# Ranking one step sooner and a shorter distance from a tile's list to its gathers, in a two-layer graph kernel

## The chip, the cores and the metric

The kernel runs on one core of one Trainium2 chip. The metric is the device time of one execution in microseconds (us). A core has five engines with instruction queues of their own: TensorE (PE, with its weight loads PEld), VectorE (DVE), ScalarE (ACT), GpSimd (POOL) and SyncE (SP), which here only issues DMAs. Each queue runs in order; between queues there are only semaphores.

## The reference

Two graph layers over 8 batches of 2048 nodes with 256 features. Layer 0 finds for each node its first 25 neighbours, gathers their normalised features and takes the maximum; layer 1 is an attention with 4 heads over the adjacency matrix.

```python
h = relu(layernorm(x))
# layer 0: A is adj != 0, S = 25
vals, idx = top_k(where(mask, -arange(N), -inf), 25)     # the first 25 neighbours
feats = where(valid, h[idx], -inf); agg = feats.max(axis=2)
agg = where(degree <= 25, maximum(agg, 0), agg)
x = x + relu(concat([h, agg]) @ W0 + b0)
# layer 1, on g = relu(layernorm(x)); adj is used again
hp = g @ W1                                              # per head
w = leaky_relu(mask * (e_src + e_dst)); att = softmax(where(mask, w, -1e9))
out = relu(att @ hp + bias) + hp; layernorm over the head, gamma, beta
x = x + out
```

## The kernel before

All is cut into tiles of 128 rows: 16 tiles a batch (NT), 128 in all (NB). Each engine runs the same outer loop over steps j, written out by hand, and inside a step over 16 places s (`for j in STEPS`, `for s in range(NT)`). What is done in a step follows from fixed distances between the stages. GpSimd alone has no steps: its loop (L578) runs over tiles, and waits place it.

- Mask stage, tile j + 1: SyncE loads two halves of the adjacency tile (`load_adj`, L404), ScalarE makes a mask (L1158), PE turns it, ScalarE copies it out, SyncE stores it (`store_mask`, L427). In step j VectorE finds tile j's neighbour list (`first_neighbours`, L600, s = 0 to 4) into `stage`. Meanwhile the table of normalised rows is made, two pieces a step up to step 31 (`load_x0`, `store_table`).
- Ranking, once a batch: rows are sorted by their number of neighbours, so that the tiles of the sorted order need only SLOTS = 25 to 11 gathers each (ORDER alternates long and short ones: 25, 11, 23, 12, 21, 13, 20, 14, 19, 14, 18, 15, 18, 16, 17, 16 gathers). `row_ranks` (L658) runs on VectorE at s = 0, 9 and 10 and on PE at 4 and 7, with a copy on ScalarE at 5, in step 16b + 16 (`batch_at(j, NT)`). Its result `ranku` is announced by `rank_ok`. `whole_checks` (L917) stands at the end of step 16b + 15.
- Lists: GpSimd scatters 16 pieces of `stage` to `idxs_d` in memory (`scatter_lists`, L543), for batch 0 ahead of all else, for the others 8 after each of the tiles 11 and 12 of the batch before. SyncE loads the sorted lists of tile k two steps ahead (`load_lists`, L410, step k + LAG - 2, s = 6), and for the first tile of a batch waits for all 16 scatters (`lists_out`).
- Gathers, tile k = j - LAG: `columns` (L626) turns the list into row numbers a step sooner. GpSimd issues the tile's own rows (`gather_own`), the scatter of the finished rows of tile k - 3 (`scatter_row`), and three groups of gathers (`gather_group`, L562), one DMA for each of its 11 to 25 neighbours. Each group has one buffer: it waits for `red_ok`, VectorE's reduction of the same group of the tile before. `take_max` (L686) is at s = 4 and 5, 9 and 10, 14 and 15 of step k + LAG + 1.
- Dense part of layer 0, tile j - DENSE, with DENSE = LAG + 2.
- Units of layer 1, 16 for each batch, unit j - EDGES: 16 tile pairs each, with `srcb` loaded by SyncE (`load_src`, L444, s = 9 of the step before), `rb` on ScalarE three places ahead, `gt` on VectorE (L816), products on PE. EDGES = NT + LAG + 4. The factors and values of a batch are made at FACTORS and VALUES = NT + LAG + 3.

With LAG = 21 the steps run from -1 to 170: no gathers before step 21, the first unit in step 41, the last mask in step 126, the last gathers in step 148, the last unit in step 168.

Of the kernel before, what the change touches and what calls it, by code (L numbers as in the profile page):

```python
# [57 lines left out]
D, DR = 6, 4  # L58
NX = N // (2 * P) * B
AHEAD, BEHIND = 3, 2  # L60
LAG = NT + 5
DENSE = LAG + 2
FACTORS = VALUES = NT + LAG + 3
EDGES = FACTORS + 1
# [50 lines left out]
def graph_layers(nc, x, adj, w0, b0, w1, a_src, a_dst, bias1, gamma1, beta1, c_ident, c_bits, c_base, c_bit, c_ofs, c_own, c_levels, c_room, c_below, out):  # L115
    with ExitStack() as ctx:
# [209 lines left out]
        def batch_at(j, offset):  # L326

            b, rest = divmod(j - offset, NT)
            return b if rest == 0 and 0 <= b < B else None
# [49 lines left out]
        def whole_run(block):  # L379
# [158 lines left out]
            @block.gpsimd  # L538
            def _(pool):
                def at(ap):  # L540
                    return bass.IndirectOffsetOnAxis(ap=ap, axis=0)

                def scatter_lists(b, k):  # L543
                    if k == 0:
                        pool.wait_ge(rank_ok, b + 1)
                    pool.indirect_dma_start(out=idxs_d[0:(b + 1) * N], out_offset=at(ranku[b % 2][:, k:k + 1]),  # L546
                                            in_=stage[b % 2][:, k, :], in_offset=None).then_inc(lists_out, 16)

                def scatter_row(k):
                    b = k // NT  # L550
                    pool.wait_ge(hp_ok, 2 * (k + 1))
                    pool.indirect_dma_start(out=rows_d[0:(b + 1) * ROWS], out_offset=at(sidx[k % 6][:, S:IDW]),  # L552
                                            in_=row[k % 2][:], in_offset=None).then_inc(rows_out[k % 2], 16)

                def gather_own(k):
                    pool.wait_ge(sidx_in[k % 6], (k // 6 + 1) * 16)
                    free(pool, x1_ok, k - 2)
                    pool.indirect_dma_start(out=hx[k % 3][:].rearrange("p i c -> p (i c)"), out_offset=None,
                                            in_=table[0:(k // NT + 1) * ROWS], in_offset=at(sidx[k % 6][:, S:IDW]))\
                        .then_inc(hx_in[k % 3], 16)  # L560

                def gather_group(k, g):  # L562

                    free(pool, red_ok, 2 * ((k - 1) * NR + g + 1) if k else 0)
                    if g == 0:
                        pool.wait_ge(gidx_ok, k + 1)
                    first = gathered_before(k, g)
                    for i in range(group_size(k, g)):
                        pool.indirect_dma_start(out=gath[g][:, i, :], out_offset=None, in_=table_h[0:2 * (k // NT + 1) * ROWS],  # L569
                                                in_offset=at(gidx[k % 3][:, first + i:first + i + 1])).then_inc(g_in[g], 16)  # L570

                def gathered_before(k, g):
                    return sum(group_size(k, i) for i in range(g))

                pool.wait_ge(zero_out, 32)
                for k in range(NT):
                    scatter_lists(0, k)
                for k in range(NB):  # L578
                    if k % NT == 0:
                        wait_table(pool, k // NT)  # L580
                    gather_own(k)
                    if k >= 3:
                        scatter_row(k - 3)
                    for g in range(NR):
                        gather_group(k, g)
                    b, i = divmod(k + LAG - NT, NT)
                    if i < 2 and 0 < b < B:
                        for n in range(8 * i, 8 * i + 8):
                            scatter_lists(b, n)
                for k in range(NB - 3, NB):  # L590
                    scatter_row(k)

            @block.vector
            def _(dve):
# [63 lines left out]
                def row_ranks(b, piece):  # L658
                    if piece == 0:

                        dve.wait_ge(idx_ok, (b + 1) * NT)
                        dve.wait_ge(mask_ok, 2 * (b + 1) * NT)
                        v.tensor_scalar(stage[b % 2][:, :, S], own[:], float(b * ROWS), None, ALU.add)
                        halves_of = chk[b % 2][:, 0, :].rearrange("p (k f) -> p k f", f=2)
                        link(v.tensor_tensor(rank[:], halves_of[:, :, 0], halves_of[:, :, 1], ALU.add))
                        link(v.tensor_scalar(rank[:], rank[:], -float(N), 0.125, ALU.add, ALU.mult))
                        link(v.tensor_scalar(rank[:], rank[:], float(S), None, ALU.min))
                        v.tensor_tensor(onehot[:], over(rank[:], 1, [P, IDW, NT]), over(levels[:], 2, [P, IDW, NT]),
                                        ALU.is_equal).then_inc(onehot_ok, 1)
                    elif piece == 1:  # L670

                        dve.wait_ge(rank_ps, b + 1)
                        v.tensor_tensor(srt, onehot[:], cps[:, 0:IDW * NT].rearrange("p (c k) -> p c k", k=NT), ALU.mult)\
                         .then_inc(rank_used, 1)
                        dve.wait_ge(rank_used, b + 1)
                        link(v.tensor_reduce(rank[:], srt.rearrange("p c k -> p k c"), AX_X, ALU.add))
                        v.tensor_scalar(ranku[b % 2][:], rank[:], float(b * N), None, ALU.add).then_inc(rank_ok, 1)  # L677
                    else:

                        link(v.tensor_tensor(srt2, onehot[:], over(room[:], 2, [P, IDW, NT]), ALU.mult))  # L680
                        link(v.tensor_reduce(deg[:], srt2.rearrange("p c k -> p k c"), AX_X, ALU.add))
                        link(v.tensor_tensor(deg[:], rank[:], deg[:], ALU.is_lt))
                        link(v.tensor_reduce(gtmp[:, 0:1], deg[:], AX_X, ALU.min))
                        link(v.tensor_tensor(good[:, 1:2], good[:, 1:2], gtmp[:, 0:1], ALU.min))
# [246 lines left out]
                for j in STEPS:  # L931
                    i = j + 1
                    for s in range(NT):
# [31 lines left out]
                            take_max(k, *MAXES[s])  # L965
                        if k is not None and s in (11, 15):
                            whole_max(k, s // 15)
                        b = batch_at(j, NT)
                        if b is not None and s in (0, 9, 10):
                            row_ranks(b, (0, 9, 10).index(s))  # L970
                        b = batch_at(j, FACTORS)
# [9 lines left out]
            def _(pe):  # L981
# [42 lines left out]
                def turn_h1(k):  # L1024
                    pe.wait_ge(h1_ok, k + 1)
                    b = batch_at(k + DENSE, FACTORS)
                    if b is not None:

                        pe.wait_ge(exp_in, 2 * b + 1)
                        pe.wait_ge(eT_ok, b + 1)  # L1030
                    b = batch_at(k + DENSE, NT)
                    if b is not None:

                        pe.wait_ge(rank_used, b + 1)
                    for i in range(2):
                        ins = turn(cps[:, i * P:(i + 1) * P], h1[:, i * P:(i + 1) * P], ident[:])
                    ins.then_inc(h1T_ps, 1)
# [21 lines left out]
                def row_ranks(b, piece):  # L1059
                    w = IDW * NT // 4  # L1060
                    chunk = [onehot[:].rearrange("p c k -> p (c k)")[:, i * w:(i + 1) * w] for i in range(4)]
                    if piece == 0:

                        pe.wait_ge(onehot_ok, b + 1)
                        free(pe, hT_ok, b * NT + NT - DENSE + 1)
                        for i in range(4):
                            ins = mm(cps[0:w, i * P:(i + 1) * P], chunk[i], onesb[:], start=True, stop=True)
                        ins.then_inc(tot_ps, 1)
                    else:

                        pe.wait_ge(tot_ok, b + 1)
                        for i in range(4):
                            o = cps[:, i * w:(i + 1) * w]
                            mm(o, below[:], chunk[i], start=True, stop=False)
                            for n in range(i):
                                mm(o, totb[0:w, n, :], onesb[0:w, 0:w], start=False, stop=False)
                            ins = mm(o, totb[0:w, i, :], below[0:w, 0:w], start=False, stop=True)
                        ins.then_inc(rank_ps, 1)
# [37 lines left out]
                for j in STEPS:  # L1116
                    i = j + 1
                    for s in range(NT):
                        k = tile_at(j - DENSE)
                        if s == 1 and k is not None:  # L1120
                            turn_activations(k)
                        b = batch_at(j, NT)
                        if b is not None and s in (4, 7):
                            row_ranks(b, s // 7)
                        b = batch_at(j, FACTORS)
# [24 lines left out]
            def _(act):  # L1150
# [120 lines left out]
                for j in STEPS:  # L1271
                    i = j + 1
                    for s in range(NT):
# [10 lines left out]
                        u0, u1, u2 = (unit_at(j - EDGES - d) for d in range(3))  # L1284
                        if s == 0 and tile_at(j - DENSE - 1) is not None:
                            projected_out(j - DENSE - 1)
                        if s == 5 and batch_at(j, NT) is not None:
                            totals_out(batch_at(j, NT))
                        if s in (3, 7) and tile_at(i) is not None:
                            make_mask(i, s // 7)  # L1290
                        if s == 3 and tile_at(j - DENSE) is not None:
# [354 lines left out]
```

## Time and profile before

| | |
|---|---|
| median of 3 runs | 4323.76 us (4322.08 to 4329.93) |
| profiled execution, device time | 4333.21 us |
| its span, first to last instruction | 4331.5 us |
| mean granted TensorE clock | 0.90 of full |
| busy | PE 74%, DVE 82%, ACT 67%, POOL 60% |
| DMA | 788 MB, 182 GB/s |

The profile is one execution. The busy share of an engine is over the whole span; the stages have different limits. A row of the timeline gives start, duration and, in brackets, how long the engine was idle before and what ended that. An instruction that issues a DMA is shown by its time on the engine, not by the DMA's. Adjacent like instructions are merged in it (x2 and so on).

### The profile page before, as it was taken

How to read it: one execution, taken by the hardware profiler on the slowest of the kernel's cores; microseconds unless marked ns; L12 is line 12 of the kernel's file. 1: busy time of each engine (PE TensorE's matmuls, PEld its weight loads, DVE VectorE, ACT ScalarE, POOL GpSimd, SP SyncE). 2: the span in 40 equal slices, each digit the busy share in tenths (PEclk: the TensorE clock that was granted, in tenths of full speed). 3: DMA queues.
4: the chain of work that ended last, by engine and by line, in shares of the span. 5: the costliest groups of instructions: out<-in, count | busy, mean ns of one | idle time of the engine just before them, and what ended most of it. 6: DMA issues, size and time to landing. Idle time of an engine off the chain costs nothing. (4 is left out here: it accounts for less than half of the span.)

```text
span 4331.5 us, 139338 instructions
## 1 busy us (share of the span) xinstructions
PE 3214.6 (74%) x55988; PEld 2942.7 (68%) x55988; DVE 3568.3 (82%) x9639; ACT 2922.5 (67%) x6970; POOL 2586.8 (60%) x2564
## 2 busy tenths in 40 slices
PE   1113433399878888798869987898879886998897
PEld 1112322398768877688758876888778776888897
DVE  4457765899898989898999989898989788886666
ACT  4544422478777877787778777787778666777675
POOL 0016777667766777577756775677757776772000
PEclk9998555699988999799979998999989997999899
DMA  6668865666665767575656666666756455553221
GB/s 204 223 209 257 262 188 184 189 194 211 201 188 180 222 188 218 165 225 178 218 170 209 204 203 180 184 216 194 220 169 198 135 156 150 150 163 97 67 79 29
DMA packets 365760, 788.21 MB, mean 182 GB/s; under 512 B 95137, under 2 KB 180786, under 8 KB 365106
## 3 DMA queue, kind: packets, MB, share of 16 engines
q1 hardware_dynamic: 236082, 424.25, 31.0%
q0 software_dynamic: 129024, 354.98, 27.2%
q8 instruction: 442, 7.24, 0.7%
q14 instruction: 212, 1.74, 0.1%
HBM read 625.23 MB, written 153.76 MB: 180 GB/s over the span
## 5 line engine op out<-in xcount | busy, mean ns | idle before, releaser
L569 POOL DMA_INDIRECT gath<-table,gidx x2176 | 2194.0, 1008 | 936.4 <-issue 637.0
L1248 ACT ACTIVATE rb<-srcb,kd 128x512 bf16<-128x512 f32 x2048 | 1422.9, 717 | 596.4 <-DVE gt L816 577.9
L1092 PE MATMUL acc<-val,gt 128*128 128x130 bf16 x24576 | 1672.4, 226 | 102.6 <-DVE gt L816 84.6
L1092 PEld LDWEIGHTS acc<-val,gt 128*128 128x128 bf16 x24576 | 1528.7, 100 | 176.5 <-DVE gt L816 107.3
L694 DVE TENSOR_REDUCE part<-gath 128x128 f32<-128x768 f32 (+6 forms) x768 | 1073.5, 1400 | 244.0 <-DMA gath<-table,gidx 243.4
L816 DVE TENSOR_TENSOR gt<-rb,maskq 128x512 bf16<-128x512 bf16 x2048 | 839.8, 418 | 195.6 <-PE acc L1092 172.7
L1108 PE MATMUL macc<-val,maskq 128*128 128x65 bf16 x24576 | 858.6, 195 | 60.6 <-issue 48.4
L1108 PEld LDWEIGHTS macc<-val,maskq 128*128 128x128 bf16 x24576 | 822.3, 99 | 67.3 <-issue 64.6
L1001 PE MATMUL tps<-identb,mask_h 128*128 128x128 bf16 x2048 | 193.6, 250 | 385.8 <-ACT mask_h L1164 385.5
L1001 PEld LDWEIGHTS tps<-identb,mask_h 128*128 128x128 bf16 x2048 | 146.9, 112 | 421.4 <-ACT mask_h L1164 401.0
L1174 ACT ACTIVATE mT<-tps,minus 128x1024 bf16<-128x1024 bf16 x256 | 282.0, 1102 | 88.6 <-PE tps L1001 88.6
L546 POOL DMA_INDIRECT idxs_d<-stage,ranku x128 | 133.6, 1044 | 310.1 <-DVE ranku L677 271.4
L1011 PE MATMUL kps<-w_sb,hT 128*128 128x256 f32 x1024 | 296.5, 440 | 8.0 <-ACT hT L1156 8.0
L1164 ACT ACTIVATE mask_h<-adj_h,minus 128x1024 bf16<-128x1024 int32 x256 | 290.9, 1136 | 0.0
L1234 ACT CAST val<-flat 128x520 bf16<-128x520 f32 x256 | 155.7, 618 | 135.9 <-DVE flat L802 118.6
L1011 PEld LDWEIGHTS kps<-w_sb,hT 128*128 128x128 f32 x1024 | 214.3, 220 | 41.7 <-ACT hT L1156 10.0
L1044 PE MATMUL cps<-r,hT 128*128 128x264 f32 x512 | 172.7, 466 | 90.4 <-ACT hT L1188 90.3
L617 DVE MAX8 k<-key 128x8 f32<-128x256 f32 x512 | 215.7, 421 | 3.4
L1044 PEld LDWEIGHTS cps<-r,hT 128*128 128x128 f32 x512 | 100.6, 219 | 125.6 <-ACT hT L1188 113.1
L735 DVE BATCH_NORM_STATS2 st<-outq 128x6 f32<-128x256 f32 x128 | 48.2, 418 | 155.3 <-DMA outq<-x 155.3
L1259 ACT ACTIVATE graw<-f,negm 128x64 f32<-128x64 f32 x512 | 170.3, 336 | 8.1 <-DVE negm L862 8.1
L552 POOL DMA_INDIRECT rows_d<-row,sidx x128 | 129.9, 1015 | 67.2 <-issue 38.4
(158 smaller groups left out, 3695.0 us busy)
## 6 DMA issues: line engine op xcount, KB each, us to landing
adj_h<-adj SPq DMA_DIRECT2D x256, 512.0 KB
maskT_d<-mT SPq DMA_DIRECT2D x128, 512.0 KB
maskq<-maskT_d SPq DMA_DIRECT2D x128, 512.0 KB
gath<-table,gidx POOLq DMA_INDIRECT x2176
table<-outq SPq DMA_DIRECT2D x64, 512.0 KB, 6.5
srcb<-src_d SPq DMA_DIRECT2D x128, 256.0 KB
hpl<-rows_d SPq DMA_DIRECT2D x128, 130.0 KB
hq<-rows_d SPq DMA_DIRECT2D x32, 520.0 KB
```

The source lines that it names most:

```text
L569: pool.indirect_dma_start(out=gath[g][:, i, :], out_offset=None, in_=table_h[0:2 * (k // NT + 1) * ROWS], in_offset=at(gidx[k % 3][:, firs ...
L617: top.done(v.max(eight, key[:]))
L694: v.tensor_reduce(part[:, g, c], gath[g][:, 0:n, c].rearrange("p s c -> p c s"), AX_X, ALU.max)\
L816: v.tensor_tensor(gt[n % D][:].rearrange("p (t r) -> p t r", t=Q), rb[n % DR][:].rearrange("p (t r) -> p t r", t=Q), maskq[q % 2][:, :, jt ...
L1001: ins = turn(tps[:, i * P:(i + 1) * P], mask_h[hf][:, i * P:(i + 1) * P], identb[:])
L1011: mm(o, hT[:, i, :], w0_sb[:, i, :], start=(i == 0), stop=False)
L1044: ins = mm(cps[:, 0:W1N], h1T[:, i, :], r1[:, i, :], start=(i == 0), stop=(i == 1))
L1092: ins = mm(o, gt[n % D][:, t * P:(t + 1) * P], val[:, jt * H + h, part, :], start=(jt == 0 and part == 0 and t % 2 == 0), stop=(jt == NT - ...
L1108: ins = mm(macc[:, t * w:(t + 1) * w], maskq[q % 2][:, t, jt, :], val[:, jt * H + h, part, E + 1:V], start=(t == 0 and jt == 0 and part == ...
L1164: a.activation(mask_h[hf][:], adj_h[hf][:], ACT.Square, bias=minus1[:, 0:1], scale=4.0, accum_out=chk[k // NT % 2][:, 0, m % (2 * NT):m % ...
L1174: a.activation(mT[k % 2][:, hf * (NT // 2):(hf + 1) * (NT // 2), :].rearrange("p t r -> p (t r)"), tps[:], ACT.Sign, bias=minus1[:, 0:1], ...
L1248: a.activation(rb[n % DR][:], srcb[h % 2][:], ACT.Relu, bias=kd[b % 2][:, jt, h:h + 1], scale=BIG).then_inc(relu_ok, 1)
```

## The change

`LAG` goes from NT + 5 to NT + 3, and with it DENSE, FACTORS, VALUES and EDGES; the loop has two steps fewer. A new constant RANKS = NT - 1 puts the ranking of batch b at step 16b + 15. The list scatters of a later batch no longer follow a tile's three groups but stand behind each of them (3, 3 and 2), and they belong to the tiles 12 and 13 of the batch before. VectorE no longer waits for the last list of the batch ahead of the ranking; GpSimd waits for it ahead of the first scatter.

```diff
-LAG = NT + 5
+LAG, RANKS = NT + 3, NT - 1
                     if k == 0:
                         pool.wait_ge(rank_ok, b + 1)
+                        pool.wait_ge(idx_ok, (b + 1) * NT)
...
+                    b, i = divmod(k + LAG - RANKS, NT)
                     for g in range(NR):
                         gather_group(k, g)
-                    b, i = divmod(k + LAG - NT, NT)
-                    if i < 2 and 0 < b < B:
-                        for n in range(8 * i, 8 * i + 8):
-                            scatter_lists(b, n)
+                        if i < 2 and 0 < b < B:
+                            for n in range(8 * i + 3 * g, 8 * i + min(3 * g + 3, 8)):
+                                scatter_lists(b, n)
...
                     if piece == 0:
-                        dve.wait_ge(idx_ok, (b + 1) * NT)
                         dve.wait_ge(mask_ok, 2 * (b + 1) * NT)
...
-                        b = batch_at(j, NT)
+                        b = batch_at(j, RANKS)
                         if b is not None and s in (0, 9, 10):
                             row_ranks(b, (0, 9, 10).index(s))
...
-                    b = batch_at(k + DENSE, NT)
+                    b = batch_at(k + DENSE, RANKS)
                     if b is not None:
                         pe.wait_ge(rank_used, b + 1)
...
-                        free(pe, hT_ok, b * NT + NT - DENSE + 1)
+                        free(pe, hT_ok, b * NT + RANKS - DENSE + 1)
```

The places of `row_ranks` on PE and of `totals_out` on ScalarE change from NT to RANKS in the same way.

## Rows read from the trace of the kernel before

**Rows 1.** The page, part 1: busy us, share of the span, instructions.

```profile
PE 3214.6 (74%) x55988; PEld 2942.7 (68%) x55988; DVE 3568.3 (82%) x9639; ACT 2922.5 (67%) x6970; POOL 2586.8 (60%) x2564
```

**Rows 2.** Windows: stretch, length; busy us (x) of PE, PEld, DVE, ACT, POOL; clock, DMA.

```profile
577.00:827.00 250.00, 90.29 (x489) 61.43 (x487) 165.49 (x383) 73.50 (x146) 190.00 (x198) 0.58 0.59 178
1517.00:1679.00 162.00, 141.00 (x2616) 130.44 (x2616) 143.60 (x393) 124.85 (x311) 124.53 (x124) 0.99 0.66 208
```

**Rows 3.** Waits of SyncE's queue, 27 to 260 us: in total, times, longest.

```profile
SPq L483 <- DMA table<-outq: 179.7, 32, 7.3
```

**Rows 4.** Timeline of DVE: tile 18's and tile 20's first key, starts of their steps.

```profile
290.46 0.42 DVE L605 SCALAR_TENSOR_TENSOR key<-kps,base 128x256 f32<-128x256 f32 x1
...
319.86 0.42 DVE L605 SCALAR_TENSOR_TENSOR key<-kps,base 128x256 f32<-128x256 f32 x1
```

**Rows 5.** Timeline of SP and POOL: first list load, first gather.

```profile
310.65 0.47 SPq L417 DMA_DIRECT2D sidx<-idxs_d  x1
...
332.53 0.96 POOL L569 DMA_INDIRECT gath<-table,gidx  x1 [14.68 <-DVE gidx L655]
```

**Rows 6.** Timeline of POOL, around the list scatters of batch 3.

```profile
1509.78 1.05 POOL L569 DMA_INDIRECT gath<-table,gidx  x1 [3.05 <-DVE part L694]
...
1516.83 1.01 POOL L569 DMA_INDIRECT gath<-table,gidx  x1 [0.81 <-DVE part L694]
...
1523.14 1.19 POOL L546 DMA_INDIRECT idxs_d<-stage,ranku  x1 [0.30 <-issue]
...
1560.37 1.47 POOL L546 DMA_INDIRECT idxs_d<-stage,ranku  x1 [0.30 <-issue]
```

**Rows 7.** Timeline of DVE: reductions of gathered groups in the same stretch.

```profile
1526.80 1.26 DVE L694 TENSOR_REDUCE part<-gath 128x128 f32<-128x640 f32 x1
...
1532.57 1.26 DVE L694 TENSOR_REDUCE part<-gath 128x128 f32<-128x640 f32 x1
...
1566.45 1.49 DVE L694 TENSOR_REDUCE part<-gath 128x128 f32<-128x768 f32 x1 [4.76 <-DMA gath<-table,gidx]
...
1681.97 2.09 DVE L694 TENSOR_REDUCE part<-gath 128x128 f32<-128x1152 f32 x1 [5.62 <-DMA gath<-table,gidx]
```

**Rows 8.** Timeline of DVE: whole_checks, ranking pieces, what follows each.

```profile
1485.36 0.17 DVE L921 TENSOR_TENSOR deg<-chk 128x16 f32<-128x16 f32 x1
...
1488.23 0.19 DVE L663 TENSOR_SCALAR stage<-own 128x16 uint32<-128x16 f32 x1
...
1489.44 0.42 DVE L816 TENSOR_TENSOR gt<-rb,maskq 128x512 bf16<-128x512 bf16 x1
...
1506.06 0.57 DVE L673 TENSOR_TENSOR flat<-onehot,cps 128x416 f32<-128x416 bf16 x1
...
1507.66 0.42 DVE L816 TENSOR_TENSOR gt<-rb,maskq 128x512 bf16<-128x512 bf16 x1
...
1509.42 0.58 DVE L680 TENSOR_TENSOR flat<-onehot,room 128x416 f32<-128x416 bf16 x1
...
1511.54 0.43 DVE L816 TENSOR_TENSOR gt<-rb,maskq 128x512 bf16<-128x512 bf16 x1
```

**Rows 9.** Timeline of DVE: starts of steps 64, 65, 128 and 129.

```profile
1486.98 0.42 DVE L816 TENSOR_TENSOR gt<-rb,maskq 128x512 bf16<-128x512 bf16 x1
...
1516.93 0.42 DVE L816 TENSOR_TENSOR gt<-rb,maskq 128x512 bf16<-128x512 bf16 x1
...
3349.06 0.42 DVE L816 TENSOR_TENSOR gt<-rb,maskq 128x512 bf16<-128x512 bf16 x1
...
3376.06 0.42 DVE L816 TENSOR_TENSOR gt<-rb,maskq 128x512 bf16<-128x512 bf16 x1
```

**Rows 10.** Timeline of SP and ACT: list load, srcb's load, the unit's first read.

```profile
1575.98 0.38 SPq L417 DMA_DIRECT2D sidx<-idxs_d  x1
...
1588.85 0.48 SPq L450 DMA_DIRECT2D srcb<-src_d  x1
...
1595.67 0.73 ACT L1248 ACTIVATE rb<-srcb,kd 128x512 bf16<-128x512 f32 x1
```

More of the change, by code:

```diff
@@ L1121, in _ @@
                             turn_activations(k)
-                        b = batch_at(j, NT)
+                        b = batch_at(j, RANKS)
                         if b is not None and s in (4, 7):
@@ L1286, in _ @@
                             projected_out(j - DENSE - 1)
-                        if s == 5 and batch_at(j, NT) is not None:
-                            totals_out(batch_at(j, NT))
+                        if s == 5 and batch_at(j, RANKS) is not None:
+                            totals_out(batch_at(j, RANKS))
                         if s in (3, 7) and tile_at(i) is not None:
```

## The prediction

> **What bounds the kernel now.** I number everything by steps, the kernel's own outer loop (172 of them). Only their number and the wait that ends each kind of step matter here, so I read the trace by steps and not by busy shares: VectorE is busy 82% of the span and GpSimd 60% [rows 1], yet GpSimd's share hides that it issues without a break for long stretches. In 577 to 827 us it runs 198 instructions in 250 us, in 1517 to 1679 us 124 in 162 us [rows 2]: 1.26 and 1.31 us for one, of which 0.30 is the issue gap seen ahead of nearly each [rows 6]. There are four kinds of stretch.
>
> Steps 0 to 20, no gathers: no engine is the bound. SyncE's queue waits 179.7 of 233 us for the landing of stored table rows before it may load the next ones, 32 times [rows 3]. A step lasts (319.86 - 290.46) / 2 = 14.7 us [rows 4].
>
> Steps 21 to 40, gathers but no units of layer 1: mostly GpSimd's issue (the 198 in 250 us), VectorE waiting for it.
>
> Steps 41 to 147: VectorE and GpSimd take turns, in a pattern that repeats every 16 steps. Read GpSimd at 1509.78 and 1516.83: it waits 3.05 and 0.81 us for VectorE's reductions [rows 6]. After that it issues without a stop up to the last group of tile 0 of the next batch, and VectorE waits for that group 5.62 us at 1681.97 [rows 7]. So over these some 165 us GpSimd's queue sets the time; outside of them VectorE does. Stalls of VectorE inside the stretch (4.76 us at 1566.45) cost nothing by themselves.
>
> Steps 149 on: units only, untouched.
>
> **The change part by part.** LAG falls by two, and with it DENSE, FACTORS, VALUES and EDGES. The distance from a tile's gathers to its unit stays; what falls is the distance from its mask and list to its gathers. So the loop has 170 steps, and the gather and unit work stands where it stood relative to each other, with the mask stage and the ranking two and one steps later against it. I write "old time" for the place of that work in the trace of before.
>
> (1) Two steps of the first kind go. First gather: now list load at 310.65, first gather at 332.53 [rows 5], in steps 19 and 20; they come in steps 17 and 18, 29.4 us sooner [rows 4]. The 16 scatters of batch 0 have room: from the rank, at s = 9 of step 15, to the list load, at s = 6 of step 17, are 29 places or 29/16 x 14.7 = 26.6 us, and they take 16 x 1.26 = 20.2. Gain **29.4**. The table work of two steps moves under gathers; there GpSimd's issue covers it (a tile has 17 gathers on average and 3 more DMAs, 20 x 1.26 = 25.2 us, more than 14.7). If it doesn't, the 29.4 goes back (rival C).
>
> (2) Ranking and whole_checks move in VectorE's order, against the gathers, from the step in which tile 11 is gathered to tile 12's. Their VectorE time is 1.62 (1485.36 to 1486.98) + 1.21 (1488.23 to 1489.44) + 1.60 (1506.06 to 1507.66) + 2.12 (1509.42 to 1511.54) = 6.55 us [rows 8]. Now it lies ahead of the reductions on which GpSimd waits at 1509.78 and 1516.83. The two waits, less the issue gap 3.26 us, go, so tile 11's gathers end at 1522.84 (0.30 before the scatter at 1523.14) - 3.26 = 1519.6, and with own and row (2.6) GpSimd is ready for tile 12's first group at 1522.2. That group needs tile 11's first reduction, which ends now at 1526.80 + 1.26 = 1528.06 [rows 7] and then 6.55 - 1.21 = 5.34 sooner (the first ranking piece now precedes it): 1522.7. Today's 1522.84 with own and row is 1525.4. Gain 2.7 us for each batch whose stretch begins in this way.
>
> (3) The scatters come as 3, 3 and 2 between groups, twice. Their number is the same. The first scatter behind a gather took 1.19 and 1.47 us [rows 6] where the mean instruction takes 1.31 - 0.30 = 1.01: 0.2 to 0.5 for a change of kind, I take 0.35, in the middle. Four more such changes for each batch: 1.4 us loss. So batches 2 to 6 win 2.7 - 1.4 = 1.3 each, **6.5**; batch 1 lies in a stretch without idle time on GpSimd and loses **1.4**.
>
> (4) The waits for rank_ok and idx_ok. GpSimd comes to them after tile 12's first group of 6, at 1522.7 + 6 x 1.31 = 1530.6. The rank is out at: second group's first reduction at 1532.57 [rows 7] - 5.34 = 1527.2, + 1.26, + 1.60 = 1530.1. Cost 0, margin 0.5 us; VectorE did not idle before the product with PE's sums at 1506.06 [rows 8], so PE isn't the late one. Behind the wait stand 8 scatters and 12 gathers of tile 12. Bounds: 0 to 2 us a batch. idx_ok is satisfied half a step sooner.
>
> (5) The mask stage now runs two steps further into the tail. A step of the same gathers cost 1516.93 - 1486.98 = 29.95 us with mask and lists and 3376.06 - 3349.06 = 27.00 without [rows 9]: 2.95 each, 5.9 for two, ahead of batch 7's stretch. There tile 11's reduction then ends 5.34 sooner and 5.9 later; the gain of (2) turns into 5.9 - 2.7 = 3.2 loss, with (3) **4.6**.
>
> (6) SyncE's queue. Lists of batch b are loaded in the same old step as now, but the last scatter, now issued before tile 13's gathers, comes after them: in the stretch above at 1522.7 + 28 x 1.31 (tile 12 with 8 scatters, own and row) + 24 x 1.31 (tile 13 with its 8) = 1590.8. SyncE stands at the list load from about 1571 (now 1575.98 [rows 10]; the step begins some 5 us sooner as 4.76 of stall goes [rows 7]). Held some 20 us plus the landing. A bound for that is 6.4 us, from the end of the last gather at 1560.07 (0.30 before the scatter at 1560.37 [rows 6]) to the reduction at 1566.45 [rows 7]. Behind it wait the second half of the next adjacency tile (wanted a step later) and srcb of the next unit, now issued at 1588.85 and read by ScalarE at 1595.67 [rows 10], so landed within 6.8 us. It would come at 1593 to 1604. VectorE wants the unit's first rb behind the reductions of tile 13's third group, issued by 1588.2: at 1591 (two of 1.49 [rows 7]) to 1598 (with the 6.4): stall 0 to 10 us, plus some 1.5 for the row squares behind it on ScalarE. Cover: VectorE has 5.62 us of waiting left at 1681.97, and about 3 more as its stall at 1566.45 shrinks more than GpSimd's schedule moves. Cost 0, bound 4 us for each of batches 2 to 6.
>
> The Trainium skill (Perfetto Trace Analysis, DMA Instruction, SWDGE) says that the profiler ends a GpSimd DMA when the last descriptor is made, not when data has moved. The 6.4 us above agree. The skill's fit (DMA: Bandwidth & Descriptors, Anatomy of one DMA) would put a 13 KB scatter's landing at an estimated 2.0 us and (6) at its low end; the sum would stay the same.
>
> Sum: -29.4 - 6.5 + 1.4 + 4.6 = **-29.9 us**. The profiled execution (span 4331.5, time 4333.2) would become 4303.3; it lies 9.4 over the median, from which I count: 4323.8 - 29.9 = **4294**.
>
> **The rivals.** A, slower: SyncE's hold of (6) is not covered. ScalarE's queue is in order, and with rb stand the squares, h1T and row copies; if all of the 20 + 6 us reach VectorE beyond 8.6 of cover, it loses 17 us in each of batches 2 to 6: 4294 + 85 = 4379. It decides from 30 / 5 = 6 us uncovered a batch (then 4324). For: the order of the queue is certain. Against: all that is held is wanted half a step to a step later, and GpSimd sets that stretch.
> B, no change: rank_ok comes late since the margin is 0.5 us. GpSimd's stop adds to its chain one for one; 4 us in six batches is 24: 4318. Against: PE's sums were ready ahead of VectorE.
> C, no change: the fill is set by the table's round trips, and the two steps' share is given back under gathers: 29.4 back, 4323. Against: the 25.2 us of GpSimd a tile, over the 14.7 that the round trips need.
> D, larger gain: changes of kind cost nothing, and batch 7 loses nothing: -29.4 - 13.5 = 4281 or a little less.
>
> **How the numbers follow.** Forecast 0.68 (4285 to 4312), D 0.10, A 0.09 (half of it near no change), B 0.05, C 0.05, others slower 0.03. 0.2%, about what a measurement can tell, is 8.6 us: faster below 4315. Faster 0.78, same 0.15, slower 0.07. The range takes in D and the upper bounds of (4) and (6): 20 + 5 over the forecast. 4276 to 4319.
>
> **What would show it.** First gather at about 303 us; first unit 28 to 32 us sooner. GpSimd without waits between tile 11's groups; a wait ahead of the scatter under 1 us. SyncE's list loads right behind the last scatter, ScalarE waiting for srcb once a batch, and VectorE still waiting at tile 0's last group: if that wait is gone, A has begun. Wrong: a first gather not sooner by 25 us or more, or batches 2 to 6 longer than before by over 2 us.

## The result

The changed kernel takes **4302.8 us** (median of 4 runs, 4295.7 to 4303.7) against 4323.5 (median of 4, 4322.1 to 4329.9): ratio **0.9945, 95% interval 0.9933 to 0.9957**, some 21 us faster. The forecast was 4294, the range 4276 to 4319.

| | before | after |
|---|---|---|
| median | 4323.5 us | 4302.8 us |
| profiled execution, time | 4333.2 | 4303.3 |
| its span | 4331.5 | 4301.7 |
| first gather starts at | 332.5 | 303.3 |
| first unit's first edge at | 826.8 | 799.7 |

The two spans differ by 29.8 us, which is the forecast's 29.9 almost to the digit, and is luck: the profiled execution of before lay 9 us over its median, that of after on it.

The page of after, part 1, and its waits (who waited for whom: total, times, longest):

```profile
PE 3207.4 (75%) x55988; PEld 2941.4 (68%) x55988; DVE 3567.9 (83%) x9639; ACT 2921.6 (68%) x6970; POOL 2589.4 (60%) x2564
```

```profile
POOL gath L570 <- DVE part L694: 284.4, 83, 14.7
...
DVE part L694 <- DMA gath<-table,gidx: 183.8, 54, 10.1
ACT rb L1248 <- DMA srcb<-src_d: 83.7, 11, 13.7
DVE gt L816 <- ACT rb L1248: 44.3, 58, 5.3
```

```profile
SPq L417 <- DMA idxs_d<-stage,ranku: 161.0, 7, 29.6
```

Busy times are as before [rows 1]. New is the last row: SyncE waits at its list load for the scatters, 7 times and 161 us in all. Two waits have grown: ScalarE's for srcb (6.6 us in all before, 83.7 now) and VectorE's for ScalarE's rb (17.4 and 44.3).

The fill, POOL's timeline of after, answers to [rows 5]: 29.2 us sooner.

```profile
303.31 0.96 POOL L570 DMA_INDIRECT gath<-table,gidx  x1 [14.97 <-DVE gidx L656]
```

The stretch of batch 3 that [rows 6] show, now POOL's timeline of after: tile 12's first group waits 2.26 us for VectorE, the waits of 3.05 and 0.81 us are gone, and the first scatter follows its group without a wait for the rank.

```profile
1499.32 1.10 POOL L570 DMA_INDIRECT gath<-table,gidx  x1 [2.26 <-DVE part L694]
...
1507.85 1.41 POOL L547 DMA_INDIRECT idxs_d<-stage,ranku  x1 [0.30 <-issue]
1509.57 0.97 POOL L547 DMA_INDIRECT idxs_d<-stage,ranku  x1 [0.30 <-issue]
...
1566.59 0.97 POOL L547 DMA_INDIRECT idxs_d<-stage,ranku  x1 [0.30 <-issue]
```

And SyncE's hold with what hangs on it, timelines of SP, ACT and DVE of after, answering to [rows 10] and [rows 7]: the last scatter ends at 1567.6 (row above), the list load goes out at 1568.76 where SyncE had come to it at 1548.5, srcb behind it; ScalarE reads srcb after 13.17 us of waiting, VectorE waits 4.67 for the first rb.

```profile
1548.07 0.33 SPq L407 DMA_DIRECT2D adj_h<-adj  x1
1568.76 0.33 SPq L417 DMA_DIRECT2D sidx<-idxs_d  x1
1569.14 0.43 SPq L407 DMA_DIRECT2D adj_h<-adj  x1
1569.62 0.43 SPq L450 DMA_DIRECT2D srcb<-src_d  x1
```

```profile
1575.35 0.72 ACT L1248 ACTIVATE rb<-srcb,kd 128x512 bf16<-128x512 f32 x1 [13.17 <-DMA srcb<-src_d]
```

```profile
1576.16 0.42 DVE L816 TENSOR_TENSOR gt<-rb,maskq 128x512 bf16<-128x512 bf16 x1 [4.67 <-ACT rb L1248]
```

### The profile page after: what moved, and what is told of

Read it like the earlier page. It is cut to its first block and busy times, and to the rows that moved or that the text cites. A ratio compares the mean times of both kernels' runs of the same rounds, so it can differ in the third digit from the quotient of the medians.

```text
span 4301.7 us, 139344 instructions
## 1 busy us (share of the span) xinstructions
PE 3207.4 (75%) x55988; PEld 2941.4 (68%) x55988; DVE 3567.9 (83%) x9639; ACT 2921.6 (68%) x6970; POOL 2589.4 (60%) x2564
```

## The experiments

Twelve kernels ran. For all of them I read three numbers from the timelines, besides the first gather: *stretch*, from the start of tile 10's gathers to the start of the next batch's tile 0 (mean of the four that end in batches 3 to 6); *landing*, from the end of the issue of tile 0's last gather to the start of its reduction on VectorE (mean of batches 2 to 6); *period*, 16 steps from the first VectorE product of one batch's unit 14 to that of the next (mean of the first four). Ratios are to runs of before on the same chip in the same job. Single profiled executions of one kernel differ by 1 to 2 us in a period.

| kernel | median us | ratio (95%) | first gather | stretch | landing | period |
|---|---|---|---|---|---|---|
| before | 4323.5 | 1 | 332.5 | 172.0 | 3.3 | 465.6 |
| before_again | 4318.5 | one run | 331.8 | 171.3 | 3.1 | 463.4 |
| lag21 | 4316.5 | 0.9977 (0.9967 to 0.9986) | 332.5 | 166.3 | 4.7 | 461.6 |
| lag20 | 4295.8 | 0.9928 (0.9913 to 0.9942) | 317.5 | 167.9 | 3.2 | 460.4 |
| the change | 4302.8 | 0.9945 (0.9933 to 0.9957) | 303.3 | 168.6 | 6.1 | 463.5 |
| after_again | 4301.8 | 0.9940 (0.9925 to 0.9955) | 304.1 | 168.9 | 5.6 | 464.1 |
| blocks | 4301.2 | 0.9941 (0.9927 to 0.9955) | 303.4 | 169.0 | 5.6 | 463.0 |
| burst_late | 4293.9 | 0.9930 (0.9916 to 0.9943) | 299.3 | 168.2 | 6.4 | 464.1 |
| list_late | 4288.9 | 0.9914 (0.9901 to 0.9928) | 304.3 | 169.7 | 3.4 | 462.2 |
| dve_late | 4292.4 | 0.9925 (0.9913 to 0.9938) | 303.9 | 169.1 | 2.7 | 461.9 |
| dve_later | 4310.7 | 0.9976 (0.9964 to 0.9988) | 306.5 | 168.2 | 6.1 | 463.5 |
| later_tile | 4452.1 | 1.0291 (1.0275 to 1.0307) | 303.6 | | 6.5 | 490.4 |
| lag18 | 4283.8 | 0.9903 (0.9889 to 0.9918) | 295.4 | 166.9 | 6.0 | 462.3 |
| lag18_late | 4264.2 | 0.9864 (0.9849 to 0.9879) | 289.3 | 167.3 | 3.4 | 459.7 |

**before_again**: the kernel before, a second profile.

> The kernel before once more, for a second profile. The first profiled execution lay 9 us over the median. If that was chance, this one gives about 4324 us and the stretches of 16 steps between tile 14 of batches 3, 4 and 5 differ from the 466 to 467 us of the first profile by 1 us or more somewhere; if the profiler itself costs 9 us, it gives 4333 again.

Time 4318.5, span 4316.9: the 9 us were chance. The four periods from tile 14's first gather to the next batch's, batches 1 to 5, were 463.6, 467.1, 466.4 and 466.0 in the first profile and 463.8, 463.9, 464.0 and 461.9 in this one, so nothing under some 2 us a period is read out of a single profile below.

**lag20** and **lag21**: how much of the gain is fill?

```diff
-LAG, RANKS = NT + 3, NT - 1
+LAG, RANKS = NT + 4, NT - 1      # lag20; lag21: NT + 5
```

> The change with LAG = NT + 4 instead of NT + 3: one step of the fill is given back, the ranking stays at 16b + 15, the scatters stand between the groups of tiles 11 and 12 (where they were blocks before), so the last scatter lies ahead of SyncE's list load and SyncE is not held. Theory of the fill (two steps of 14.7 us): first gather 14.7 us sooner than before, time about 4323.5 - 15 = 4308, 4302 to 4312. Rival, the gain comes from the new place of ranking and scatters in the gathers' stretch and not from the fill: about 4303 as with NT + 3. Rival, SyncE's hold of 20 us costs 4 us or more a batch with NT + 3: then this one is at or below 4303, since it has no hold.

> The change with LAG left at NT + 5: only the ranking a step sooner and the scatters between the groups, now of tiles 10 and 11. Theory of the fill: nothing of the 29.4 us, first gather at 332 us as before; ranking's 4.9 us now lie a step ahead, four more changes between gather and scatter cost some 1.4 us a batch, together 4316 to 4332, most likely 4324. Rival, place of the work: 4310 or less.

The first gather comes at 332.5, 317.5 and 303.3 us for 21, 20 and 19 steps: 14.2 to 15.0 us a step, where [rows 4] give 14.7. But both kernels beat what I expected. lag21, without any gain in the fill, is 0.9977 of before, 10 us: the stretch is 5 to 6 us shorter. So ranking and scatters do bring something by their new place, and more than my 1.3 us a batch: in batches 2 to 7 of lag21 GpSimd has no wait over 0.5 us in the whole stretch, where before has the 3.05 and 0.81 of [rows 6] in five batches and a third wait, 2.7 and 1.5 us, in two of them. And lag20 is 31 us faster than before where I expected 15, and not slower than the change, which has a step less. The third theory of its expectation holds: the second step of LAG wins 14 us of fill and loses about 20 elsewhere. (In three batches of lag20 GpSimd waits 1.2 to 1.3 us for the rank, so a margin of this kind is thin.) In the table the difference between lag20 and the change is not in the stretch (167.9, 168.6) but in the landing (3.2, 6.1) and so in the period (460.4, 463.5).

**blocks**: the price of switching between gathers and scatters.

```diff
                     for g in range(NR):
                         gather_group(k, g)
-                        if i < 2 and 0 < b < B:
-                            for n in range(8 * i + 3 * g, 8 * i + min(3 * g + 3, 8)):
-                                scatter_lists(b, n)
+                    if i < 2 and 0 < b < B:
+                        for n in range(8 * i, 8 * i + 8):
+                            scatter_lists(b, n)
```

> The change, but the 8 scatters stand as a block behind the three groups of tile 12 and of tile 13. GpSimd's number of instructions is the same. Theory (each switch from gathers to scatters costs 0.2 to 0.5 us, four fewer a batch): 3 to 10 us faster than the change, 4293 to 4300. Rival, the switches cost nothing: 4303. Rival, the scatters between the groups fill time in which GpSimd would wait for VectorE's next reduction: the change is the faster one and this one gives 4305 to 4315.

0.9941 against 0.9945 and 0.9940: no difference. The first scatter behind a gather takes 1.06 us in the mean in the change (36 of them, from 850 us on), a scatter behind a scatter 0.98; in lag20 both take 1.00. The 1.4 us a batch that I booked for four more switches don't show. The 1.19 and 1.47 of [rows 6] were no chance, though: in both profiles of before the first scatter of each of the two blocks takes 1.18 to 1.20 and 1.46 to 1.51 us (once 2.27) in batches 2 to 6. But in the kernel blocks, with the same two switches a batch, both take 0.99 to 1.00. So the switch alone is not the reason, and what is stays open. Where the scatters stand within a tile doesn't matter for the time.

**list_late**: take the hold away.

```diff
-                        if s == 6 and tile_at(j - LAG + 2) is not None:
+                        if s == 10 and tile_at(j - LAG + 2) is not None:
                             load_lists(j - LAG + 2)
```

> The change, with SyncE's list load four places later in its step (s = 10 instead of 6), so that the second adjacency half and the next unit's srcb are issued ahead of the wait for the last scatter. Theory after the last four runs (the 20 us hold makes VectorE wait some 5 us for rb, and its load burst, now later against GpSimd, makes tile 0's last group land 6 us after its issue instead of 3): ScalarE's wait for srcb of 13 us is gone, the landing is back near 3 us, a period of 16 steps takes 460.4 instead of 463.5, so 5 x 3 = 15 us faster than the change, 4283 to 4292, about 0.990 of before. Rival, the hold is covered as I predicted: no change, 0.994 to 0.995.

0.9914, 13 us faster than the change: as expected. SyncE still waits for the scatters, but srcb and the adjacency half are out before. VectorE, timeline of list_late, batch 3: it doesn't wait for rb any more, but for tile 14's last group (5.36 us; 2.6 to 3.0 in the other four of batches 2 to 6), a wait that the change doesn't have: the hold had used it up and more.

```profile
1563.72 1.44 DVE L694 TENSOR_REDUCE part<-gath 128x128 f32<-128x768 f32 x1 [6.05 <-DMA gath<-table,gidx]
...
1595.46 1.46 DVE L694 TENSOR_REDUCE part<-gath 128x128 f32<-128x768 f32 x1 [5.36 <-DMA gath<-table,gidx]
```

Why does it cost anything, if VectorE in the change still waits 3.39 us for tile 0's last group? Look at that group in both. First the change, timelines of SP, POOL and DVE in order of time: SyncE's loads and stores, tile 0's last gather, its reduction.

```profile
1641.61 0.40 SPq L473 DMA_DIRECT2D out<-outq  x1
1642.69 0.33 SPq L407 DMA_DIRECT2D adj_h<-adj  x1
1643.06 0.82 SPq L450 DMA_DIRECT2D srcb<-src_d  x1
1643.97 0.40 SPq L442 DMA_DIRECT2D maskq<-maskT_d  x1
1647.53 0.32 SPq L429 DMA_DIRECT2D maskT_d<-mT  x1
...
1648.63 0.95 POOL L570 DMA_INDIRECT gath<-table,gidx  x1 [0.30 <-issue]
...
1655.07 2.15 DVE L694 TENSOR_REDUCE part<-gath 128x128 f32<-128x1152 f32 x1 [3.39 <-DMA gath<-table,gidx]
```

Then list_late:

```profile
1636.10 0.39 SPq L473 DMA_DIRECT2D out<-outq  x1
1637.17 0.33 SPq L407 DMA_DIRECT2D adj_h<-adj  x1
1637.55 0.63 SPq L450 DMA_DIRECT2D srcb<-src_d  x1
...
1638.78 0.39 SPq L442 DMA_DIRECT2D maskq<-maskT_d  x1
1642.01 0.32 SPq L429 DMA_DIRECT2D maskT_d<-mT  x1
...
1645.82 1.17 POOL L570 DMA_INDIRECT gath<-table,gidx  x1 [0.30 <-issue]
...
1651.31 2.10 DVE L694 TENSOR_REDUCE part<-gath 128x128 f32<-128x1152 f32 x1 [5.15 <-DMA gath<-table,gidx]
```

SyncE's step is timed by the other engines, so when VectorE is late, its five transfers (512 KB each, srcb 256: 2304 KB) are late too. In list_late the mask store goes out 5.0 us before POOL's issue ends and the last group lands 4.3 us after it; in the change 2.1 before, and 5.5 after. The kernel before, timelines of SP and POOL, is like list_late: 6.2 us before, and 3.5 after, by the reduction at 1681.97 [rows 7].

```profile
1672.20 0.32 SPq L429 DMA_DIRECT2D maskT_d<-mT  x1
...
1677.48 0.95 POOL L569 DMA_INDIRECT gath<-table,gidx  x1 [0.30 <-issue]
```

The DMA engines around it, windows of 4 us in the change and in list_late (busy of PE, PEld, DVE, ACT, POOL, then clock, DMA share, GB/s):

```profile
1646.00:1650.00 4.00, 3.60 (x101) 3.51 (x98) 4.00 (x4) 3.26 (x13) 2.96 (x4) 1.00 1.00 326
1650.00:1654.00 4.00, 3.27 (x61) 2.98 (x58) 1.67 (x7) 3.65 (x13) 3.20 (x3) 1.00 0.96 362
```

```profile
1644.00:1648.00 4.00, 3.68 (x68) 3.40 (x66) 2.16 (x8) 3.20 (x11) 3.08 (x4) 1.00 0.96 368
1648.00:1652.00 4.00, 2.42 (x28) 2.14 (x28) 0.69 (x1) 2.12 (x6) 3.08 (x4) 1.00 0.62 203
```

In the change they are still full for 4 us after the last gather's issue; in list_late they have fallen to 0.62 (0.59 in before, 1679 to 1683 us).

The same holds from batch to batch. In lag21, which has no hold, the mask store goes out 5.0 us ahead in batches 2 and 4, with landings of 3.6 and 3.9, and 2.1 ahead in batch 3, with 6.2. And the landing reaches the time of the kernel. From tile 0's first gather to tile 10's, the mean of batches 2 to 6 is 291.7 to 293.1 us in the six profiles with a landing of 2.7 to 3.4 (both of before, lag20, list_late, dve_late, lag18_late), 294.6 in lag21 (4.7), and 294.3 to 296.4 in the seven with 5.6 to 6.5: some 3 us more for 3 us of landing.

**burst_late**: move the burst, leave the hold.

```diff
-                        if s in (4, 10) and r < 2 and 0 <= q < B * NQ:
+                        if s in (4, 14) and r < 2 and 0 <= q < B * NQ:
...
-                        if s == 11 and tile_at(i) is not None:
+                        if s == 15 and tile_at(i) is not None:
                             store_mask(i)
```

> The change with the hold left in, but the second mask load and the mask store four places later in each step (s = 14 and 15 instead of 10 and 11). If it is the burst of transfers in front of tile 0's last group that costs (landing 6 us instead of 3), the landing falls to 3 to 4 us though VectorE still waits for rb: 5 to 12 us faster than the change, 0.991 to 0.993 of before. If VectorE's lateness itself costs, no change: 0.994 to 0.995. A burst that collides with another group would make it slower.

A miss of design. A place on SyncE's queue is no point in time: nothing it waits for lies between places 11 and 15, so in batch 3 the mask store went out 1 us later, 0.8 us before the end of POOL's issue instead of 2.1, and the landing stayed (6.4). Its 0.9930 is at the edge of the change's interval; its first gather is 4 us sooner (299.3), so the order of SyncE's queue counts in the fill too, which I didn't follow up. It tells nothing of the burst.

**later_tile**: a longer hold.

```diff
-                    b, i = divmod(k + LAG - RANKS, NT)
+                    b, i = divmod(k + LAG - RANKS - 1, NT)
```

> The change, with the scatters one tile later (13 and 14 instead of 12 and 13), so SyncE is held for some 45 us instead of 20. If a longer hold costs what VectorE can't cover: 15 to 25 us more a batch, in batches 2 to 6, together 4375 to 4430. Rival, GpSimd sets that stretch whatever SyncE does: 4300 to 4312.

1.0291, 129 us slower than before, 149 than the change; I had written 4375 to 4430, so it costs more than I thought. A period takes 490.4 us, 27 more. ScalarE's wait for srcb in batch 3:

```profile
1630.34 0.72 ACT L1248 ACTIVATE rb<-srcb,kd 128x512 bf16<-128x512 f32 x1 [39.66 <-DMA srcb<-src_d]
```

This is rival A of the prediction with the cover gone: 26.5 us more of waiting, 27 us more a period, one for one.

**dve_late** and **dve_later**: is it the lateness or the hold? On top of list_late, so without the hold, idle work on VectorE at the point where the hold had made it wait:

```diff
+                        if s == 0 and u0 is not None and u0 % 16 == 11:
+                            for n in range(12):      # dve_later: 28
+                                v.tensor_reduce(spare[:, n:n + 1], base[:], AX_X, ALU.max)
```

> The kernel with the later list load (0.9914 of before), with 12 idle reductions of a constant, about 4 us of VectorE, at the start of the step in which SyncE's hold made it wait for rb, once a batch; no hold. If VectorE's lateness in itself brings the loss, because SyncE's burst of transfers then falls onto tile 0's last group: its landing goes from 3.4 to about 6 us after the issue, a period grows by 2 to 3 us, together 4298 to 4306, 0.994 to 0.996 of before. If GpSimd's queue covers 4 us of VectorE, as I predicted: 4289 to 4292. If only the hold itself costs, in another way: also 4289 to 4292.

The 12 take 4.00 us and the period stays, 461.9: they go into the wait for tile 14's last group, which is gone in batches 2 to 6. The landing stays too (2.7). The 4292.4 us are at the edge of the 4289 to 4292 that I gave for "covered". I had overlooked this first cover when I chose 4 us. So the next one:

> As the kernel with the later list load and 12 idle reductions, but with 28 (12 took 4.00 us, so 9.3 us). The 12 were absorbed by a wait of 5.36 us for tile 14's last group; 9.3 leave VectorE some 4 us late ahead of tile 0's last group, as late as the hold left it, without a hold. If that lateness is what costs, through SyncE's burst on the last group: its landing goes from 2.7 to 5.5 us or more, a period takes 463.5 instead of 461.9, time 4298 to 4306, 0.994 to 0.996. If GpSimd's queue covers it (VectorE had 4.5 us of waiting left there): landing under 4 us, 4289 to 4295.

Timelines of dve_later, the idle work, then POOL's last gather of tile 0, the mask store and the reduction:

```profile
1572.61 9.23 DVE L946 TENSOR_REDUCE spare<-base 128x1 f32<-128x256 f32 x28
```

```profile
1650.49 0.94 POOL L571 DMA_INDIRECT gath<-table,gidx  x1 [0.30 <-issue]
...
1650.63 0.32 SPq L430 DMA_DIRECT2D maskT_d<-mT  x1
...
1657.38 2.13 DVE L695 TENSOR_REDUCE part<-gath 128x128 f32<-128x1152 f32 x1 [2.63 <-DMA gath<-table,gidx]
```

Landing 6.1 instead of 2.7, in each of batches 2 to 6 (5.5 to 7.0 against 2.4 to 3.1), period 463.5 instead of 461.9, both as written down. The period's 1.6 us are less than what two profiles of one kernel differ by; what stands clear is the part from tile 0 to tile 10, 295.4 against 292.4 us. VectorE still waits for tile 0's last group (2.63 us here), so its lateness reaches the next tile by the landing alone, or nearly: with a landing of 2.7 the wait would have been gone and VectorE under 1 us late. So a late VectorE, without a held SyncE, brings the late landing and the loss. Not shown is the last link by itself: no run moved SyncE's transfers without moving VectorE. The total, 4310.7, is above the 4298 to 4306 that I gave. From tile 14 of the last batch to the end it takes 455.9 us and dve_late 443.1: two blocks of idle work lie there, 18.5 us against 8.0, and more of the 18.5 shows; how it gets through I didn't follow.

**after_again**: 

> The change once more, on the chip of the next two, for a comparison on one chip and a second profile: 0.9945 of before as measured, 0.993 to 0.996; the period of batch 7, 473.3 us in the first profile where the kernel with blocks of scatters had 463.1, comes out at 462 to 466 if it was chance.

0.9940. The sixth period from tile 14 to tile 14, 473.3 us in the first profile, is 466.0: chance for the most part. The difference lies between tile 0 and tile 10 of batch 6 (301.6 and 294.4); the stretch into batch 7 is alike, 171.8 and 172.0.

**lag18** and **lag18_late**: one step further, with the hold and without.

```diff
-LAG, RANKS = NT + 3, NT - 1
+LAG, RANKS = NT + 2, NT - 1
...
-                        if i < 2 and 0 < b < B:
-                            for n in range(8 * i + 3 * g, 8 * i + min(3 * g + 3, 8)):
+                        if i == 0 and 0 < b < B:
+                            for n in range((0, 6, 11)[g], (6, 11, 16)[g]):
                                 scatter_lists(b, n)
...
-                        if s == 6 and tile_at(j - LAG + 2) is not None:
+                        if s == 10 and tile_at(j - LAG + 2) is not None:      # lag18_late only
```

> One step further: LAG = NT + 2, all 16 scatters of a batch between the groups of one tile (6, 5 and 5 in tile 13), the list load at s = 10. Fill 14.7 us shorter than with NT + 3, of which up to 8 go back as SyncE waits for batch 0's scatters (20 us of them for 26.6 - 14.7 + 3.7 = 15.6 us of room) while the fill hangs on SyncE; the last scatter of later batches stands where it stood. First gather at 289 to 297 us; time 4272 to 4285, 0.987 to 0.990 of before. Rival, GpSimd's queue with 34 instructions for one tile makes the next tile's groups late and VectorE waits more: 4290 to 4305.

> The kernel with LAG = NT + 2, but the list load at s = 6 as in the change, so SyncE is held again. Against 0.9864 with the later load: 13 us more for later batches (what the later load won with NT + 3), and up to 4 us in the fill, where SyncE sets the time and now comes four places sooner to the wait for batch 0's scatters: 4277 to 4285, 0.989 to 0.991 of before. Rival, the hold costs more the nearer the scatters: over 4290.

lag18_late takes **4264.2 us, 0.9864 of before** (0.9849 to 0.9879), the fastest of all, below the 4272 to 4285 that I gave, and by the ratios some 35 us faster than the change. The first gather comes at 289.3, a full step sooner than list_late's 304.3, so batch 0's scatters hold nothing up. 16 scatters in one tile cost nothing: the stretch is 167.3 us. lag18 with the load at s = 6 is 17 us behind by the ratios: 6.1 in the fill (295.4) and the rest in the periods, landing 6.0 again.

## Why the prediction was right, and where not

- **The fill (1)**: 29.2 us measured at the first gather, 29.4 forecast. lag20 and lag18_late lie on the same line at 14 to 15 us a step. Rival C is out: of the 29.2 us at most 2.1 came back under the gathers (first unit 27.1 us sooner).
- **GpSimd's stretch (2)**: right in kind and size. The waits of 3.05 and 0.81 us are gone, a new one of 2.26 (less the issue gap 1.96) has come; I had allowed 0.5 of that. Stretch 172.0 and 171.3 to 168.6 and 168.9 us, 2.9 gained where (2) alone said 2.7. Over the five that end in batches 2 to 6 the two profiles of each kernel give 15.4 us.
- **Switches (3)**: the term was mis-sized, 1.4 us a batch booked, under 0.4 measured (four times 0.08). The readings were right, but their reason isn't the switch (blocks).
- **Waits in GpSimd (4)**: right, no wait at the first scatter (0.30, the issue gap) in any batch. Rival B is out.
- **The mask stage in the tail (5)**: the size came out, the cause is not shown. The stretch into batch 7 took 168.6 and 167.4 us before, 171.8 and 172.0 in the change, 3.9 more; I had 3.2, and 4.6 with (3). But lag21, whose mask stage stands where before has it, takes 168.7, and lag18_late, whose mask stage runs a step further than the change's, 167.5. So the two steps of mask stage under gathers are not what sets this stretch in those kernels, and the 3.9 us may have another reason.
- **SyncE's hold (6)**: this is the step that failed, with the price 0. Its geometry was right: held for 20 us (20.3 measured from 1548.5), srcb the item that counts, VectorE waiting for rb by 4.67 us in a forecast of 0 to 10. What failed is the inference that a wait of 5.62 us for tile 0's last group covers it. GpSimd's issue does; the landing doesn't: in all 14 profiles it goes with how late SyncE's transfers are issued, and SyncE follows VectorE. By two profiles of each kernel the landing is 5.9 us for 3.2, 2.7 more in each of batches 2 to 6 (batches 1 and 7 keep theirs, 2.4 and 3.1), 14 us in all, of which list_late gives 13 back. My upper bound was 4 us a batch, so it was inside the range. TensorE's granted clock is no rival here: its mean is 0.896 in dve_late's profiled run and 0.904 in list_late's, with the same period.

The sum by measured terms, means of the two profiles of each kernel: -28.5 (fill) - 15.4 (stretches into batches 2 to 6) + 15.8 (tile 0 to tile 10 of these batches, where the landing's 14 us appear) + 3.9 (stretch into batch 7) = -24 us. The spans give -22.5, the medians -20.7. Against the forecast of -29.9, 9 us more were gained in the stretches than the 6.5 that I had credited, and the 14 us of the landing were not seen. Two errors of opposite sign stand in the sum, so that the median came within 9 us of the forecast is in part luck. Rival A as I wrote it, with SyncE's hold coming through in full, didn't occur, but later_tile shows that it waits one tile further.

## What to carry to other kernels

A stall is not free because another engine is later still. Ask what the stalled engine's lateness moves: here, as far as the runs show, it moved a burst of SyncE's transfers onto the one that the chain hung on. And on an in-order DMA queue put the load that may wait for someone else last among a step's loads; that one line was worth 13 us here, and with it the distance could be cut by a further step, 25 us more.

## What I had not expected of the hardware

Tile 0's last group, 9 gathers of 128 KB each, lands 2.4 to 4.3 us after the end of its issue on GpSimd when the last of SyncE's five transfers (2304 KB) was issued 4.2 us or more before that end, 4.7 to 5.2 us when it was issued 3.5 before, and 5.1 to 7.1 us when it was issued within 2.1 us of it or after it (batches 2 to 6 of all 14 profiles). The two kinds of DMA share the same engines, whose share, in windows of 4 us that begin within 1 us after the issue in batch 3, is 0.96 in the change and 1.02 in dve_later, and 0.59 in before and 0.62 in list_late. The Trainium skill (DMA: Bandwidth & Descriptors, Issuing engines are not separate DMA queues) says that DMAs interleave on the same engines whoever started them; the traces agree. The Trainium skill (DMA: Bandwidth & Descriptors, Anatomy of one DMA) gives a fixed cost of 2.0 us for one such DMA; the landing was longer than that in all 14 profiles.
